# Two fused transformer layers on 8 cores: the second layout of the queries copied by DMA, the score bias behind the first scores, fills and orders moved

## The edit

The queries are projected once. Two DMAs inside SBUF make their second layout, moved by 32 partitions; the pair scores wait for both. The second projection on PE and its store by ACT are gone, and the weights are packed anew. The score bias is a task of its own, `sb`, behind the first scores, with its copy on DVE. One warm-up matmul is added, and fills stand at other places in the list; those of the loop that come ahead of `oz` go to another bank and wait for its reader. The task orders of PE, DVE and ACT change in many places, among them `vp` 0 (now behind the last `x1`), `vp` 2 (now behind the first pair scores) and the tasks of the last layers.

```diff
-WARM_UP = 8
+WARM_UP = 9
 HR = P // DH0
+Q_MOVES = 2
...
-ORDER_PE = [("sw", 0), ("sc", 0), ("mix", 0), ("fill", 1), ("sc", 1), ("sc", 2), ("kv", 0), ("fill", 2), ("pt", 0),
-            ("x1", 0), ("fill", 4), ("fill", 1), ("pt", 1), ("x1", 1), ("nt", 0), ("sc", 3), ("pt", 2), ("kp", 0),
-            ("nt", 1), ("qp", 0), ("x1", 2), ("kp", 1), ("pt", 3), ("vp", 0), ("x1", 3), ("qp", 1), ("nt", 2),
-            ("vp", 1), ("nt", 3), ("kp", 2), ("kp", 3)]
-ORDER_DVE = [("sw", 0), ("st0", 0), ("mix", 0), ("as", 0), ("st0", 1), ("pn", 0), ("st0", 2), ("as", 1), ("st1", 0),
-             ("pn", 1), ("as", 2), ("no", 0), ("st1", 1), ("pn", 2), ("no", 1), ("st0", 3), ("as", 3), ("pn", 3),
-             ("st1", 2), ("no", 2), ("vo", 0), ("st1", 3), ("no", 3), ("vo", 1)]
+ORDER_PE = [("sw", 0), ("fill", 2), ("sc", 0), ("sb", 0), ("sc", 1), ("mix", 0), ("fill", 1), ("kv", 0), ("sc", 2),
+            ("pt", 0), ("fill", 1), ("fill", 1), ("x1", 0), ("fill", 1), ("fill", 1), ("fill", 1), ("fill", 1),
+            ("fill", 4), ("pt", 1), ("x1", 1), ("nt", 0), ("sc", 3), ("fill", 1), ("pt", 2), ("kp", 0), ("nt", 1),
+            ("x1", 2), ("qp", 0), ("kp", 1), ("pt", 3), ("x1", 3), ("nt", 2), ("vp", 0), ("vp", 1), ("nt", 3),
+            ("kp", 2), ("kp", 3)]
+ORDER_DVE = [("sw", 0), ("st0", 0), ("sb", 0), ("mix", 0), ("as", 0), ("st0", 1), ("pn", 0), ("st0", 2), ("as", 1),
+             ("st1", 0), ("pn", 1), ("no", 0), ("as", 2), ("st1", 1), ("pn", 2), ("no", 1), ("st0", 3), ("as", 3),
+             ("st1", 2), ("pn", 3), ("no", 2), ("st1", 3), ("no", 3), ("vo", 0), ("vo", 1)]
 ORDER_ACT = [("sw", 0), ("ex", 0), ("pt", 0), ("ex", 1), ("kv", 0), ("pt", 1), ("no", 0), ("ex", 2), ("nt", 0),
-             ("no", 1), ("pt", 2), ("kh", 0), ("nt", 1), ("ex", 3), ("qh", 0), ("pt", 3), ("kh", 1), ("no", 2),
-             ("nt", 2), ("no", 3), ("qh", 1), ("nt", 3), ("kh", 2), ("kh", 3)]
+             ("no", 1), ("pt", 2), ("kh", 0), ("nt", 1), ("ex", 3), ("pt", 3), ("no", 2), ("nt", 2), ("qh", 0),
+             ("kh", 1), ("no", 3), ("nt", 3), ("kh", 2), ("kh", 3)]
 ORDER_POOL = [("r0", 0), ("r0", 1), ("r0", 2), ("r1", 0), ("r1", 1), ("r0", 3), ("r1", 2), ("r1", 3)]
-LOOP_PE = [("vp", 2), ("sc", 0), ("vp", 3), ("tu", 0), ("sc", 1), ("tu", 1), ("rr", 0), ("pv", 0), ("tu", 2),
-           ("sc", 2), ("rr", 1), ("tu", 3), ("op", 0), ("tu", 4), ("pv", 1), ("sc", 3), ("rr", 2), ("tu", 5),
-           ("zT", 0), ("pv", 2), ("tu", 6), ("e", 0, 0), ("tu", 7), ("rr", 3), ("e", 0, 1), ("op", 1), ("pv", 3),
-           ("tt", 0, 0), ("oz", 1), ("wf", 1), ("tp", 0, 0), ("zT", 1), ("tt", 0, 1), ("e", 1, 0), ("tp", 0, 1),
-           ("e", 1, 1), ("fill", 2), ("fill", 1), ("tt", 1, 0), ("wo", 0), ("tt", 1, 1), ("tp", 1, 0), ("tp", 1, 1),
-           ("fill", 1), ("uT", 0), ("fill", 2), ("wo", 1), ("ff", 0), ("uT", 1), ("fill", 2), ("ff", 1)]
-LOOP_DVE = [("mx", 0), ("mx", 1), ("vo", 2), ("vo", 3), ("rc", 0), ("tu", 0), ("mx", 2), ("tu", 1), ("mx", 3),
-            ("tu", 2), ("at", 0), ("rc", 1), ("mx", 4), ("tu", 3), ("mx", 5), ("op", 0), ("at", 1), ("rc", 2),
-            ("tu", 4), ("mx", 6), ("tu", 5), ("mx", 7), ("tu", 6), ("rc", 3), ("at", 2), ("e", 0, 0), ("tu", 7),
-            ("e", 0, 1), ("at", 3), ("op", 1), ("e", 1, 0), ("n1", 0), ("e", 1, 1), ("wo", 0), ("wf", 0), ("n1", 1),
+LOOP_PE = [("sc", 0), ("vp", 2), ("fill", 1), ("vp", 3), ("fill", 1), ("tu", 0), ("sc", 1), ("tu", 1), ("rr", 0),
+           ("pv", 0), ("tu", 2), ("sc", 2), ("tu", 3), ("rr", 1), ("fill", 1), ("fill", 1), ("pv", 1), ("op", 0),
+           ("tu", 4), ("sc", 3), ("rr", 2), ("tu", 5), ("zT", 0), ("pv", 2), ("tu", 6), ("e", 0, 0), ("tu", 7),
+           ("e", 0, 1), ("rr", 3), ("op", 1), ("pv", 3), ("tt", 0, 0), ("oz", 1), ("wf", 1), ("tp", 0, 0), ("zT", 1),
+           ("tt", 0, 1), ("e", 1, 0), ("tp", 0, 1), ("e", 1, 1), ("wo", 0), ("tt", 1, 0), ("tt", 1, 1), ("uT", 0),
+           ("tp", 1, 0), ("tp", 1, 1), ("ff", 0), ("wo", 1), ("uT", 1), ("fill", 2), ("ff", 1), ("fill", 1),
+           ("fill", 1), ("fill", 1)]
+LOOP_DVE = [("mx", 0), ("mx", 1), ("vo", 2), ("rc", 0), ("vo", 3), ("tu", 0), ("mx", 2), ("tu", 1), ("mx", 3),
+            ("at", 0), ("rc", 1), ("tu", 2), ("mx", 4), ("tu", 3), ("mx", 5), ("op", 0), ("tu", 4), ("rc", 2),
+            ("at", 1), ("mx", 6), ("tu", 5), ("mx", 7), ("at", 2), ("tu", 6), ("rc", 3), ("e", 0, 0), ("tu", 7),
+            ("e", 0, 1), ("at", 3), ("op", 1), ("wf", 0), ("e", 1, 0), ("n1", 0), ("e", 1, 1), ("wo", 0), ("n1", 1),
             ("wo", 1), ("ff", 0), ("ff", 1)]
-LOOP_ACT = [("ex", 0), ("ex", 1), ("tu", 0), ("tu", 1), ("rr", 0), ("ex", 2), ("ex", 3), ("tu", 2), ("rr", 1),
-            ("tu", 3), ("ex", 4), ("ex", 5), ("tu", 4), ("tu", 5), ("rr", 2), ("ex", 6), ("zT", 0), ("ex", 7),
-            ("tu", 6), ("tu", 7), ("rr", 3), ("e", 0, 0), ("e", 0, 1), ("tt", 0, 0), ("zT", 1), ("tt", 0, 1),
-            ("e", 1, 0), ("wo", 0), ("e", 1, 1), ("tt", 1, 0), ("tt", 1, 1), ("wo", 1), ("uT", 0), ("uT", 1)]
+LOOP_ACT = [("ex", 0), ("ex", 1), ("tu", 0), ("rr", 0), ("tu", 1), ("ex", 2), ("ex", 3), ("tu", 2), ("rr", 1),
+            ("tu", 3), ("ex", 4), ("ex", 5), ("tu", 4), ("rr", 2), ("tu", 5), ("zT", 0), ("ex", 6), ("ex", 7),
+            ("tu", 6), ("tu", 7), ("rr", 3), ("e", 0, 0), ("tt", 0, 0), ("e", 0, 1), ("zT", 1), ("tt", 0, 1),
+            ("wo", 0), ("e", 1, 0), ("e", 1, 1), ("tt", 1, 0), ("tt", 1, 1), ("uT", 0), ("wo", 1), ("uT", 1)]
...
+            sp.wait_ge(q_sb, C)
+            for turn in range(1, TURNS):
+                m = turn * DH0
+                sp.dma_start(qT[m:P, turn, :], qT[0:P - m, 0, :]).then_inc(q_turned, 16)
+                sp.dma_start(qT[0:m, turn, :], qT[P - m:P, 0, :]).then_inc(q_turned, 16)
...
+                elif name == "sb":
                     dve.wait_ge(sb_ps, 1)
                     dve.tensor_copy(score_b[:, :], PS[:, SB_BANK, 0:NK]).then_inc(sb_sb, 1)
...
-                        act.activation(qT[:, i, at], PS[:, Q_BANK, at], ACT.Identity, bias=q_bs[:, i, j:j + 1],
+                        act.activation(qT[:, 0, at], PS[:, Q_BANK, at], ACT.Identity, bias=q_bs[:, j:j + 1],
...
-                    pe.wait_ge(ld_cols, 16)
-                    for ch in range(C):
-                        mm = pe.matmul(PS[:, SB_BANK, 0:NK], b0[:, ch:ch + 1].to_broadcast([P, P]), ctxT[:, ch, :], start=(ch == 0),
-                                       stop=(ch == C - 1))
-                    mm.then_inc(sb_ps, 1)
-
                     pe.wait_ge(wn_done, 1)
                     pe.wait_ge(part_ready, 1)
                     for ch in range(C):
@@ -808,6 +811,13 @@
                                        ctx_part[:, ch, :].unsqueeze(1).to_broadcast([P, C, NK]),
                                        start=False, stop=(ch == C - 1), skip_group_check=True)
                     mm.then_inc(sw_ps, 1)
+                elif name == "sb":
+                    pe.wait_ge(ld_cols, 16)
+                    pe.wait_ge(ld_ctxT, 16)
+                    for ch in range(C):
+                        mm = pe.matmul(PS[:, SB_BANK, 0:NK], b0[:, ch:ch + 1].to_broadcast([P, P]), ctxT[:, ch, :], start=(ch == 0),
+                                       stop=(ch == C - 1))
+                    mm.then_inc(sb_ps, 1)
...
-                        pe.wait_ge(q_sb, TURNS * C)
+                        pe.wait_ge(q_sb, C)
                     for j in range(C):
                         mm = project(KEY_BANK[i], j * IW, wkT, turned(j, i * TURNS // ITEMS), i * IW, (i + 1) * IW)
                     mm.then_inc(k_ps, 1)
@@ -869,13 +879,10 @@
 
                     pe.wait_ge(nT_sb, 1)
                     pe.wait_ge(ld_qkv, 16)
-                    if i:
-                        pe.wait_ge(q_sb, C * i)
-                    else:
-                        pe.wait_ge(n_first, 2)
-                        pe.wait_ge(n_second, 2)
+                    pe.wait_ge(n_first, 2)
+                    pe.wait_ge(n_second, 2)
                     for j in range(C):
-                        mm = project(Q_BANK, Q_AT[j], wqT, turned(j, i), 0, Q_COLS[j])
+                        mm = project(Q_BANK, Q_AT[j], wqT, j * P, 0, Q_COLS[j])
...
-                    pe.wait_ge(q_sb, TURNS * C)
+                    pe.wait_ge(q_sb, C)
+                    pe.wait_ge(q_turned, 16 * Q_MOVES)
...
-                    keep_warm(n, FILL_BANK)
+                    turned_so_far = sum(task[0] == "tu" for task in LOOP_PE[:at])
+                    if ("oz", 1) in LOOP_PE[:at]:
+                        keep_warm(n, FILL_BANK)
+                    else:
+
+                        if turned_so_far:
+                            pe.wait_ge(pt_second, turned_so_far)
+                        else:
+                            pe.wait_ge(k_sb, C * ITEMS)
+                        keep_warm(n, KEY_BANK[0])
```

More of the change, by code:

```diff
@@ L76 @@
 TURNS = 2
-WQK = (HR + 1) * DH0
+WK = (HR + TURNS - 1) * DH0
 Q_COLS = [SEGS * OWN, P]
@@ L178, in two_layers @@
         ctxT = sb("ctxT", [P, C, NK])
```

(37 more changed lines are left out.)

## What the kernel has to compute

```python
x = x + L0_xattn(norm(x), ctx)        # scores = softmax((norm(x) @ W.T + b) @ ctx.T) @ ctx, 77 keys
x = x + L0_ffn(norm(x), ...)          # self-attention, 1024 tokens, 8 heads of 32
x = x + L1_xattn(ctx, ctx, norm(x), mask, ...)   # 16 heads of 16, 77 keys
x = x + L1_ffn(norm(x), weight, disha)

# in L0_ffn: segment e of 256 tokens uses only the first m = 256 >> e features
q = xm @ q_w[:, :m].T + q_b; k = xm @ k_w[:, :m].T + k_b; v = xm @ v_w[:, :m].T + v_b
attn = softmax(q @ k.T * scale) @ v
```

## Baseline

| | us |
|---|---|
| time, median of 3 runs | 94.42 (94.33 to 94.69) |
| time of the profiled execution | 94.59 |
| span of core 0, the slowest | 92.9, mean granted clock 0.944 |
| span of core 1 | 89.4, clock 0.977 |
| span of core 2 | 87.6, clock 1.000 |
| spans of cores 3 to 7 | 87.4 to 88.7, clock 0.981 to 1.000 |
| core 0, busy PE, DVE, ACT, POOL | 81.7, 50.2, 39.5, 27.9 |
| granted clock of core 0, 8 to 16 us | 0.50 |
| the same stretch on core 2 | 1.00 |
| DMA of the result (128 KB), issue to landing | 1.7 |
| DMA of `cols` on core 0, issue to landing | 5.5 |

### One profiled run, no edit

How to read it: one execution, slowest core, us unless ns; L and a number is a source line. 1 busy time by engine, 2 the same in 40 slices (tenths; PEclk the granted TensorE clock), 3 DMA queues, 4 the chain that set the end, 5 groups by cost and what they waited for, 6 DMA issues and landing times.

```text
span 92.9 us, 1643 instructions; the slowest of 8 cores (87.4 to 92.9 us)
## 1 busy us (share of the span) xinstructions
PE 81.7 (88%) x597; PEld 58.1 (63%) x597; DVE 50.2 (54%) x134; ACT 39.5 (43%) x98; POOL 27.9 (30%) x63
## 2 busy tenths in 40 slices
PE   4957999977799999999587996979999999999980
PEld 1246969952498969672254855458747777697640
DVE  1021063686586547310998489894991609664250
ACT  2311003033668860881385837659436042470210
POOL 6972011232242041978995000500000050001020
PEclk9995555799999999999999999999999999999999
DMA  0999999200011000000000000000000000000011
GB/s 9 228 241 304 255 292 336 88 0 0 9 12 14 6 4 0 4 4 0 0 0 0 7 0 0 7 0 0 0 0 7 0 0 0 0 0 0 7 54 59
DMA packets 3767, 4.52 MB, mean 49 GB/s; under 512 B 1746, under 2 KB 2607, under 8 KB 3759
## 3 DMA queue, kind: packets, MB, share of 16 engines
q1 hardware_dynamic: 3471, 4.33, 16.6%
q10 hardware_dynamic: 288, 0.09, 0.4%
HBM read 4.07 MB, written 0.26 MB: 47 GB/s over the span
## 4 chain that ended last, share of the span: by engine, by line
PE 75%; DVE 8%; ACT 6%; DMA 6%; issue 2%; ACTq 0%
PE PS L821 10%; DMA cols<-in_cols 6%; PE PS L781 6%; PE PS L944 6%; PE PS L931 6%; PE PS L1048 5%; PE PS L835 4%; PE PS L773 4%; ACT probs L718 4%; DVE neg_max L549 4%; PE PS L970 3%; PE PS L1026 3%; PE PS L1035 3%; PE PS L1067 2%; PE PS L1080 2%; PE PS L893 2%
## 5 line engine op out<-in xcount | busy, mean ns | idle before, releaser
L366 POOL TENSOR_TENSOR rstd<-ve,half_neg 128x2 f32<-128x2 f32 (+1 forms) x12 | 7.9, 662 | 48.2 <-DVE ve L628 35.8
L549 DVE TENSOR_REDUCE neg_max<-PS 128x1 f32<-128x1024 f32 (+1 forms) x8 | 9.7, 1219 | 5.5 <-PE PS L931 5.4
L718 ACT ACTIVATE probs<-PS,neg_max 128x1024 f32<-128x1024 f32 (+1 forms) x8 | 8.9, 1112 | 4.3 <-DVE neg_max L549 4.3
L482 DVE BATCH_NORM_STATS2 stats<-PS 128x6 f32<-128x256 f32 x16 | 6.1, 422 | 8.4 <-PE PS L821 6.3
L773 PE MATMUL PS<-warm 128*128 128x512 bf16 x28 | 9.2, 444 | 1.2 <-DVE warm L477 1.2
L944 PE MATMUL PS<-score_rhs,probs 128*128 128x128 f32 (+1 forms) x64 | 8.3, 272 | 2.2 <-ACT probs L718 2.2
L821 PE MATMUL PS<-score_rhs,xT 128*128 128x206 f32 x32 | 9.6, 471 | 0.5 <-ACT score_rhs L658 0.5
L944 PEld LDWEIGHTS PS<-score_rhs,probs 128*128 128x128 f32 (+1 forms) x64 | 6.6, 140 | 4.3 <-ACT probs L718 2.8
L821 PEld LDWEIGHTS PS<-score_rhs,xT 128*128 128x128 f32 x32 | 8.7, 282 | 1.0 <-issue 0.8
L781 PE MATMUL PS<-nT,w_qkv 128*128 128x256 f32 (+1 forms) x24 | 6.8, 380 | 0.0
L565 DVE COPY probsT<-PS 128x512 f32<-128x512 f32 (+1 forms) x8 | 5.2, 650 | 2.6 <-PE PS L944 2.4
(11 more groups left out here) (133 smaller groups left out, 147.7 us busy)
## 6 DMA issues: line engine op xcount, KB each, us to landing
xT<-in_xT SPq DMA_DIRECT2D x4, 256.0 KB, 5.2
w_qkv<-in_w_qkv SPq DMA_DIRECT2D x1, 896.0 KB, 8.9
w_o<-in_w_o SPq DMA_DIRECT2D x1, 512.0 KB, 10.1
w_out<-in_w_out SPq DMA_DIRECT2D x1, 512.0 KB, 10.5
w<-in_w SPq DMA_DIRECT2D x1, 256.0 KB, 3.8
rows<-in_rows SPq DMA_DIRECT2D x1, 256.0 KB, 9.3
out<-res SPq DMA_DIRECT2D x2, 128.0 KB, 1.7
v_b<-in_v_b SPq DMA_DIRECT2D x1, 128.0 KB, 9.1
```

The costliest lines, as they stand in the source:

```text
L366: return pool.tensor_tensor(dst, src, half_neg[:, 0:n], ALU.pow)
L549: dve.tensor_reduce(neg_max[0:m, t:t + 1], PS[0:m, s_banks(t), :].rearrange("p b k -> p (b k)"), X_AXIS, ALU.max, negate=True).then_inc(s_ ...
L718: act.activation(probs[0:m, t % 4, :], PS[0:m, s_banks(t), :].rearrange("p b k -> p (b k)"), ACT.Exp, bias=neg_max[0:m, t:t + 1], accum_ou ...
```

## Expected

The time was taken as that of the slowest core, core 0 before. The sum was 94.4 - 5.3 (clock) - 1.0 (order ahead of the pair scores) - 0.2 (loop) = 87.9, stated as 88.5 us, range 86.6 to 92.6.

## Timing with the edit

Run time went down by 3.7%.

The kernel takes 91.07 us (median of 4 runs, 90.91 to 91.23) against 94.56 us (94.33 to 94.80) before: ratio 0.963, interval 0.960 to 0.967.

What follows compares the result with a forecast made beforehand.

Steps and rivals of the forecast that it cites:

- the slowest core would come down to the level of the others: First scores to first turning: core 0 keeps 2.4 GHz and comes to where core 2 is, worth 5.3 us.
- core 0 is the slow core: Before the first scores: PE waits 0.84 us for `cols`, scores take 3.09 us at clock 0.50, against 1.64 on core 2.
- the later dip of core 1: Core 1 (89.4 us) dips after the idle at 14 to 20 us; eight fills now stand there.
- moving the first value projection behind the last x1: Ahead of the pair scores: the 1.6 us projection moves behind, so x1 and all that follows comes about 1.0 us earlier.
- the second projection of the queries: Behind the last x1: 1.1 to 1.3 us of PE and 0.7 of ACT go, but inside a chain of latencies.
- the copy of the queries hides: Ahead of the pair scores: the 192 KB copy starts some 4 us before them and should hide.
- the new order of the loop: Loop from the pair scores on: counted as a gain of 0 to 0.5 us, 0.2 in the sum.
- The 0.6 us that the forecast had added for the worst of eight cores: Whole kernel: the maximum of eight cores may keep some smaller dip, so 88.5 us instead of the summed 87.9.

Runs made afterwards that it cites:

- run 14: A count, not a label: the unchanged kernel before, timed 7 times beside each of two experiment groups; 94.35 to 94.87 us, but three times 90.99 to 91.44.

## Afterwards

### Why the prediction was right in its direction and too low by 2.6 us

**The main cause is the clock of PE in the first 17 us, and what changed it is how PE is kept busy ahead of the first scores.** With only this start put back into the changed kernel (eight warm-up matmuls, the score bias ahead of the first scores, no fills there), it took 94.19 us instead of 91.07, and every execution had one to three cores at 92.1 to 92.8 us among others mostly at 88 to 89. With only the ninth warm-up matmul and the fills of the first layer put into the kernel before, it took 90.43 us instead of 94.6. Which of these parts of the start does how much was not separated. In the changed kernel itself all eight cores are at a granted clock of 1.000 and between 87.9 and 89.5 us in all four executions.

**That the slowest core would come down to the level of the others: right.** It was forecast as worth 5.3 us, the difference of cores 0 and 2 in one profile, and such a core did vanish. The time fell by less, 3.5 us, because the level of the others rose. That the size held is in part luck, as the next paragraph tells: the fall of clock from which it was read is not how most of the slow cores of the kernel before lost their time, but they were slow by about as much.

**That core 0 is the slow core, through its wait of 0.84 us for `cols` and a fall of its clock: too narrow.** The kernel before was run 14 more times, and the slow core changed from one execution to the next; up to four cores were at 92.7 to 93.1 us together, and in three executions none was, which then took 91.0 to 91.4 us. None of these cores shows the mean clock of 0.944 of the traced core 0. Of the 21 times that a core was at 92.5 us or above, 19 had a mean of 0.996 to 0.999, no lower than many of their good neighbours. No trace shows how they lost their time. The form that fits is the one traced in the changed kernel with its start put back: there the slow core had no wait for `cols` but one of 0.58 us for `ctxT`, ahead of the rise of its clock, and its first 16 score matmuls took 5.07 us against 3.03 on another core of the same execution, at a granted clock that read 1.00. With the bias moved and nothing else, which takes away only the wait for `cols`, the four executions took 89.81, 91.44, 91.46 and 94.37 us. So the wait for `cols` is one of several, and the maximum over eight cores finds the worst.

**That eight fills between the first and the second turning take away the later dip of core 1 (20 to 24 us): right as far as seen.** In the changed kernel no core is below 1.000 in four executions. The prediction left out the dip of core 7 at 40 to 46 us, just behind the first pair scores, which cost that core about 1 us (88.7 for 87.5 to 87.8 us on cores 4 to 6); it is gone too, and fills were added there as well.

**That moving the first value projection behind the last x1 (the last product with the context) would bring all that follows 1.0 us forward: wrong.** The prediction took x1 as the start of a chain of latencies with room for PE's work. The chain itself said otherwise: on core 0 before it ran through PE without a gap from that x1 at 34.92 to 41.35 us. On core 2 x1 came 0.55 us earlier (28.72 for 29.27), but the moved projection, 1.6 us, now stands ahead of the last transposes in PE's list, and PE has no idle time there: the last transposes started at 33.51 instead of 33.42 us, the pair scores at 36.87 instead of 36.77. The step that failed is that the list of PE behind x1 was not added up: x1 itself (1.0), a transpose and both value projections are 4.8 us, more than the 3.9 us that DVE, GpSimd and ACT need from x1's start until the last normalised tile (`normed`), which the transposes read, is ready (28.72 to 32.57).

**That the second projection of the queries (1.1 us of PE) lay inside those latencies and counted for little: wrong for the list as changed.** With it put back between the two value projections the kernel took 92.51 us, 1.44 us more. In the kernel before it was nearer to the truth: there the last normalised tile was ready at 33.03 us and the transposes started at 33.42, so at most 0.4 us of the projection lay outside. The copy by DMA is worth 1.4 us in the new list, and the rest of the new task order ahead of the pair scores eats the same amount: a core with a good clock starts its pair scores 0.1 us later than before. Part of that is read: 0.2 us at the first turning of probabilities and 0.3 at the second (18.11 for 17.81), 0.2 us more for a fill ahead of the third, and a wait of 0.47 us ahead of the last x1, where the value projection stood before.

**That the copy of the queries hides: right.** Its two DMAs land 2.3 and 1.9 us after their issue, 2.8 us ahead of the pair scores.

**That the new order of the loop is worth 0 to 0.5 us: wrong in sign.** With the old lists of the loop the kernel took 90.07 us, 1.0 us less. With one stretch of PE's list as before (the turning of tile 4 ahead of the pair values, the row sums ahead of the turning of tile 3, and without two fills), it took 90.13 us, so nearly all of that loss sits there. In the trace two things are seen: the pair values wait 0.55 us for a copy by DVE and hold up a turning whose input was ready 0.8 us earlier (52.62 for 53.44), and PE and ACT have two tasks in opposite order, so that ACT does the copy 0.94 us later (50.94 for 50.00). What each is worth was not tried.

In sum: forecast -5.3 for the clock, -1.0 for the order ahead of the pair scores and -0.2 for the loop. Seen on a good core, the second is +0.1 and the whole of the loop and tail +1.0 (87.6 to 88.7). These two terms, missed by 1.1 and 1.2 us, are 2.3 of the 2.6 us. Between the two profiled executions that is 94.59 - 5.3 + 1.1 = 90.4 us, and 0.5 more because the slowest of the eight cores is at 89.2 and not at 88.7: 90.9, for a measured 90.91. The 0.6 us that the forecast had added for the worst of eight cores was about right. The parts don't add exactly between kernels: a slow core lost 5.3 us in the traced execution of before and 3.8 us in the changed kernel with the start put back.

### What to carry to other kernels

Before crediting a slow core to one wait, look at the spans of all cores over several executions: if the slow core wanders, the loss is a matter of chance on each core, the time is its maximum over eight, and a remedy for one wait is not enough. Here one more warm-up matmul together with fills ahead of the first scores and behind them was. When a task moves behind another in an engine's list, add up the list again up to the next task that others wait for, and compare it with the chain of the other engines; a chain that runs through this engine without a gap has no room to hide work in. Where two engines hand a pair of tasks to each other, keep the two in the same order in both lists, and put a task whose input is late behind one that is ready.

### What the runs showed of the hardware

The clock of PE starts at its lower level, 1.2 GHz, and the granted clock of the profile reads 1.00 all the same: nine warm-up matmuls of 512 columns took 4.02 us (core 2 after), 0.45 us each, and eight fills later 1.89 us, 0.24 us each. A clock that hasn't risen yet must be read from the duration of known matmuls, and only a clock that falls again shows, as 0.50 to 0.60. The Trainium skill, page "TensorE: Matmul & The Clock Gate", section "Part 1: The HAM clock gate", says of this start that "the default state is throttled, and activity releases the throttle"; the trace agrees, with the 0.45 and 0.24 us above.

Waits of about the same length near the end of the warm-up had different effects. Ahead of the score matrix, 0.40 us (core 0 of the changed kernel) and 0.84 us (core 0 of the changed kernel with its start put back) left the clock up, while 0.58 us on core 3 of that second execution came before the rise, and the rise came late. Behind the score matrix, 0.69 us on its core 7 was followed by a fall, and so was 0.84 us on core 0 of the kernel before, but not 0.52 us on core 7 there. What tells them apart was not tried. In the five traced executions with nine warm-up matmuls, 40 cores in all, no wait in these places was longer than 0.48 us, the first scores took 1.64 us on every core, and no stretch of 2 us is below 1.00.

DMAs inside SBUF of 144 and 48 KB landed after 2.3 and 1.9 us (core 2 of the changed kernel), so a third of the bytes saved 0.4 us. The Trainium skill, page "DMA: Bandwidth & Descriptors", section "Anatomy of one DMA — SWDGE (gpsimd) path", gives about 2.0 us as the fixed part of a DMA on another path; these two, issued from the queue of SP, lie near it.
